# Down product of a mixture of experts with stationary weights, its rows turned back and scattered with an add

## The chip, the core and the metric

The kernel runs on one core of a Trainium2 chip. The metric is the device time of one execution in microseconds. Before the change it is 904.36 us, the median of 3 runs (904.23 to 906.01).

The core has five engines that run side by side, each from its own queue in order, and meet only at semaphores: TensorE (PE; its weight loads are shown as PEld), VectorE (DVE), ScalarE (ACT), GpSimd (POOL) and SyncE (SP), which issues plain transfers. POOL issues the indirect ones.

## The reference

A graph layer and a mixture of experts, both on 1250 rows of 512 numbers, each with a residual. Cut to the part that matters here:

```python
x = x + gnn(layernorm(x), src, dst, W1, b1, W2, b2)
xn = layernorm(x)
top_vals, top_idx = top_k(xn @ wg, 2)              # 16 experts, 2 per row
top_w = softmax(top_vals)
dense_w = sum(one_hot(top_idx, 16) * top_w[..., None])
for e in range(16):
    h = silu(xn @ w0[e]) * (xn @ w1[e])            # 512 -> 1024
    x = x + dense_w[:, e:e+1] * (h @ wo[e])        # 1024 -> 512
```

## The kernel before

The graph layer fills the first 445 us and is not touched. After it, the rows are sorted by expert into blocks of up to 224 slots (`SLOTS`; `P` = 128 and `SB` = 96 are its two parts). Here there are 16 blocks, one for each expert, in rising order of rows. `out` already holds the residual, and each block adds its share to it.

A matrix in float32 is split in two: `w_r`, the value rounded to float32r, and `w_l`, what is left, in bfloat16. `xT_r` and `xT_l` (the block's rows, turned), and `hT_r` and `hT_l` (its hidden values), are made likewise; `w_top` and `hT_top` read the upper halves of the rounded values as bfloat16. A product is three: rounded by rounded, left by rounded, and rounded by left.

For block b, PE (`expert`, L1454) does this:

- Gate and up, for four pairs p of 128 hidden columns each (`PAIRS`). Each pair is two groups, one for gate and one for up. A group is eight float32r matmuls over 224 columns (L1470) and sixteen bfloat16 ones over the block's own width (L1475 and L1477, whose width is in a register and which the profile shows as 128x0). The weights are stationary, the rows move.
- `turn_rows(b + 1)`: eight transposes (L1443, L1446) of the next block's gathered rows `grow` into PSUM banks 0 and 1.
- The down product, in four pieces: here the hidden values are stationary and 512 weight columns move (L1492, L1493, L1496), once for the first 128 rows and once for the other 96. The result has rows on partitions, in banks 6 and 7. Blocks of at most 128 rows skip the second part (`n_parts`); that is so for the first three.

ACT rounds (`round_weights`, L668, one piece of a matrix, six pieces a block), applies silu and rounds hidden values. DVE multiplies gate and up (`gated`, L1163), makes the rests of the weights (`rest_weights`, L1040) and of the hidden values (`rest_hidden`, L1169), and at the block's end multiplies the result by the row's share and adds the sums so far (L1188):

```python
V.scalar_tensor_tensor(new_sum[0:n, a, :], ps[0:n, 6 + a, :], share[0:n, a:a + 1], part_sum[0:n, a, :],
                       ALU.mult, ALU.add).then_inc(yb_done, 1)
```

POOL goes round once a block (L552): it takes the shares out of the gathered rows (`take_share`), gathers rows for the block after next (`fetch`, into the only `grow`, once `turn_rows` has read it), waits for DVE, scatters `new_sum` to `out` (`put_sums`, L536), waits for that to land (`sum_put`), and fetches the next block's sums (`fetch_sums`, L529 and L530). A row can occur in two blocks, so a fetch must not pass the scatter before it. `hold` (L501) is a tiny operation that carries a wait.

SP loads each weight piece, 1 MB, as soon as DVE has made the rest of the piece before it in the same buffer.

Of the kernel before, what the change touches and what calls it, by code (L numbers as in the profile page):

```python
# [27 lines left out]
P = 128  # L28
# [8 lines left out]
def gnn_moe_kernel(nc, x, src, dst, W1, b1, W2, b2, wg, w0, w1, wo, out):  # L37
# [45 lines left out]
    with ExitStack() as ctx:  # L83
# [96 lines left out]
        hT_l = at("hT_l", 181760, [P, MT, SLOTS], F32R)  # L180
# [3 lines left out]
        part_sum = at("part_sum", 51200, [P, 2, D])  # L184
        new_sum = at("new_sum", 55296, [P, 2, D])
# [40 lines left out]
        over_f = sb("over_f", [1, 32])  # L226
        width_f = sb("width_f", [1, 2, 32])
        ends_f = sb("ends_f", [1, 2])
        block_width = sb("block_width", [1, 32], I32)
        part_ends = sb("part_ends", [1, 2], I32)  # L230
# [6 lines left out]
        idx_sum = sb("idx_sum", [P, 4], I32)  # L237
# [79 lines left out]
        sum_idx, share_taken, share_ready = sem("sum_idx"), sem("share_taken"), sem("share_ready")  # L317
        sum_got, sum_put = sem("sum_got"), sem("sum_put")
# [101 lines left out]
        def _(pool):  # L420
# [104 lines left out]
            def fetch_sums(b):  # L525
                g.tensor_copy(idx_sum[:, :], idx_all[:, bass.ds(b, 1), :].rearrange("p o c -> p (o c)")).then_inc(sum_idx, 1)
                pool.wait_ge(sum_idx, b + 1)
# [18 lines left out]
            fetch_sums(0)  # L546
# [12 lines left out]
            put_sums(last_block)  # L559

        @block.scalar
        def _(act):
# [150 lines left out]
            def expert(b, last):  # L713
# [25 lines left out]
            act.wait_ge(sum_put, last_block * 32 + 32)  # L739
# [3 lines left out]
        def _(v):  # L743
# [12 lines left out]
            for j, (free, n) in enumerate(((any_free, 1), (any_taken, 1), (g_trans, 1), (yb_done, 2),  # L756
                                            (y_done, 1), (wo_used, 1), (yb_ps, 1), (rested[WOA], 1), (rested[WOB], 1), (z_ps, 1), (z_done, 2), (y_ps, 1))):
# [376 lines left out]
            V.tensor_copy(ends_f[0:1, 1:2], bef[0:1, 33:34])  # L1134
            V.tensor_scalar(width_f[0:1, 0, :], tokens_f[0:1, :], 0.5, 0.25, ALU.mult, ALU.add)
            then(V.tensor_scalar(over_f[0:1, :], tokens_f[0:1, :], float(P), None, ALU.is_gt))
            then(V.scalar_tensor_tensor(over_f[0:1, :], bidx[0:1, :], bef[0:1, 33:34], over_f[0:1, :], ALU.subtract, ALU.mult))
            then(V.tensor_reduce(ends_f[0:1, 0:1], over_f[0:1, :], AX_X, ALU.min))
            then(V.tensor_scalar(ends_f[0:1, 0:1], ends_f[0:1, 0:1], bef[0:1, 33:34], None, ALU.add))
            V.tensor_copy(part_ends[0:1, :], ends_f[0:1, :])  # L1140
# [31 lines left out]
            def expert(b, last):  # L1172
                for p, piece in enumerate((WOA, WOB, W0A, W1A)):
                    gated(b, p)
                    if piece in (WOA, WOB):
                        rest_weights(piece, b + 1)
                    elif not last:
                        rest_weights(piece, b + 2)
                    rest_hidden(b, p)
                if not last:  # L1180
                    take_xT(b + 1)
                    for piece in (W0B, W1B):
                        rest_weights(piece, b + 2)
                v.wait_ge(yb_ps, b + 2)
                v.wait_ge(share_ready, b + 1)
                v.wait_ge(sum_got, b * 32 + 32)
                for a, n in ((0, P), (1, SB)):
                    V.scalar_tensor_tensor(new_sum[0:n, a, :], ps[0:n, 6 + a, :], share[0:n, a:a + 1], part_sum[0:n, a, :],  # L1188
                                           ALU.mult, ALU.add).then_inc(yb_done, 1)

            with v.Fori(0, last_block) as b:
                expert(b, False)
            expert(last_block, True)

        @block.tensor
        def _(pe):
# [257 lines left out]
            def expert(b, n_parts):  # L1454
# [3 lines left out]
                for p in range(PAIRS):  # L1458
                    half = p // (PAIRS // 2)
                    if p % (PAIRS // 2) == 0:  # L1460
                        for piece in ((W0A, W1A), (W0B, W1B))[half]:
                            pe.wait_ge(rested[piece], b + 1)
                    pe.wait_ge(h_done, b * PAIRS + p + 1)
# [65 lines left out]
```

## Time and profile before

| what | us |
| --- | --- |
| median of 3 runs | 904.36 |
| the profiled execution | 911.61 |
| its span, first to last instruction | 909.8 |
| PE busy in it | 832.0 (91%) |
| DVE busy | 621.2 (68%) |
| ACT busy | 409.9 (45%) |
| POOL busy | 270.7 (30%) |
| all 16 DMA engines, mean rate | 155 GB/s |

A row of the timeline gives the start and the length in us, the engine, the line, the operation and its operands, how many like it were merged, and in brackets the idle time before it and what ended that. Matmuls are pipelined, and their ends are modelled, so the pitch between starts is what counts. A group's length is read as the distance from one start of L1470 to the next.

### The profile page before, as it was taken

The numbers are of one execution on the slowest core, as the hardware profiler recorded it, in microseconds if no ns is written. First come the engines' busy times: TensorE is split into PE (matmuls) and PEld (weight loads), VectorE is DVE, ScalarE is ACT, GpSimd is POOL, SyncE is SP. The second block draws the span as 40 slices with busy tenths as digits, with TensorE's granted clock in tenths as the row PEclk, the third lists the DMA queues.
The fourth block names the chain that finished last, engine by engine and source line by source line (L and its number), as shares of the span: only waits on it lengthen the run. The fifth ranks groups of instructions, "written<-read, shape, count | busy, mean of one in ns | idle before, by whom it ended". The sixth has DMA issues, their size and how long they took to land.

```text
span 909.8 us, 16937 instructions
## 1 busy us (share of the span) xinstructions
PE 832.0 (91%) x6316; PEld 685.2 (75%) x6333; DVE 621.2 (68%) x912; ACT 409.9 (45%) x579; POOL 270.7 (30%) x306
## 2 busy tenths in 40 slices
PE   1999989999999999985597979999999999999994
PEld 0667877777777777874496868888898888988892
DVE  6995466556666575878896876777866777666840
ACT  1733223334443353132285765555655557455630
POOL 4020010000000001330547857544545435253421
PEclk9999999999999999995699989999999999999997
DMA  4000200111110104433599878889777787778410
GB/s 136 1 2 6 88 1 1 46 46 46 46 46 0 46 0 158 150 122 99 190 383 385 280 232 280 272 271 300 250 264 248 267 287 249 248 258 291 135 37 20
DMA packets 74064, 140.74 MB, mean 155 GB/s; under 512 B 8330, under 2 KB 12758, under 8 KB 74036
## 3 DMA queue, kind: packets, MB, share of 16 engines
q1 hardware_dynamic: 66980, 119.85, 39.0%
q0 software_dynamic: 7056, 20.51, 6.6%
q8 instruction: 18, 0.29, 0.1%
q14 instruction: 10, 0.08, 0.0%
HBM read 130.03 MB, written 12.54 MB: 157 GB/s over the span
## 4 chain that ended last, share of the span: by engine, by line
PE 73%; DVE 10%; issue 7%; POOL 4%; DMA 3%; ACT 1%; POOLq 0%; SPq 0%; DVEq 0%; ACTq 0%
PE ps L1470 10%; PE ps L1356 7%; PE ps L1345 7%; PE ps L1475 6%; PE ps L1477 6%; PE ps L1257 5%; PE ps L1402 5%; PE ps L1492 4%; PE ps L1493 4%; PE ps L1496 4%; PE ps L1342 4%; PE ps L1359 3%; DMA out<-new_sum,idx_sum 2%; DVE slots L797 2%; PE ps L1387 1%
## 5 line engine op out<-in xcount | busy, mean ns | idle before, releaser
L1040 DVE TENSOR_TENSOR w_l<-raw,w_r 128x2048 bf16<-128x2048 f32 x96 | 217.9, 2284 | 0.7 <-ACT w_r L668 0.5
L668 ACT ACTIVATE w_r<-raw 128x2048 fp32r<-128x2048 f32 x96 | 181.3, 1907 | 0.5 <-DMA raw<-in_L_ffn_wo 0.4
L1470 PE MATMUL ps<-xT_r,w_r 128*128 128x224 f32 x1024 | 150.1, 290 | 15.2 <-DVE h_f L1163 10.8
L1475 PE MATMUL ps<-xT_l,w_r 128*128 128x0 bf16 x1024 | 157.4, 233 | 0.0
L1477 PE MATMUL ps<-xT_r,w_l 128*128 128x0 bf16 x1024 | 156.1, 234 | 0.0
L1470 PEld LDWEIGHTS ps<-xT_r,w_r 128*128 128x128 f32 x1024 | 129.0, 196 | 13.6 <-DVE h_f L1163 11.2
L1492 PE MATMUL ps<-w_r,hT_r 128*128 128x512 f32 x232 | 101.4, 437 | 0.2 <-DVE hT_l L1169 0.2
L1475 PEld LDWEIGHTS ps<-xT_l,w_r 128*128 128x128 bf16 x1024 | 97.6, 98 | 3.2
L706 ACT ACTIVATE sil<-ps 128x448 f32<-128x448 f32 x64 | 34.8, 544 | 143.4 <-PE ps L1477 143.4
L1477 PEld LDWEIGHTS ps<-xT_r,w_l 128*128 128x128 bf16 x1024 | 98.4, 98 | 0.1
L467 POOL TENSOR_TENSOR pow_out<-pow_in,minus_half 128x9 f32<-128x9 f32 (+1 forms) x11 | 18.7, 1698 | 264.6 <-DVE pow_in L1020 261.4
L1493 PE MATMUL ps<-w_r,hT_l 128*128 128x512 f32 x232 | 91.3, 394 | 0.0
L1163 DVE TENSOR_TENSOR h_f<-ps,sil 128x448 f32<-128x448 f32 x64 | 39.9, 623 | 71.8 <-PE ps L1477 71.8
L1356 PE MATMUL ps<-W_r,z_r 128*128 128x512 f32 x160 | 75.3, 471 | 2.9 <-DVE z_l L965 2.9
L651 ACT ACTIVATE z_f<-ps,b_now 128x256 f32<-128x256 f32 x80 | 37.8, 473 | 88.5 <-PE ps L1345 88.4
L1345 PE MATMUL ps<-agg_l,W_b 128*128 128x256 bf16 x320 | 75.0, 275 | 0.0
L1345 PE MATMUL ps<-agg_b,W_l 128*128 128x256 bf16 x320 | 74.2, 273 | 0.0
L973 DVE TENSOR_TENSOR yacc<-ps,yacc 128x512 f32<-128x512 f32 x80 | 54.5, 689 | 20.9 <-PE ps L1359 20.5
L1188 DVE SCALAR_TENSOR_TENSOR new_sum<-ps,share,part_sum 128x512 f32<-128x512 f32 (+1 forms) x32 | 22.5, 744 | 62.2 <-PE ps L1496 42.7
L1356 PE MATMUL ps<-W_r,z_l 128*128 128x512 f32 x160 | 63.8, 398 | 0.0
L1496 PE MATMUL ps<-w_l,hT_r 128*128 128x512 bf16 x232 | 61.3, 382 | 0.0
L1342 PE MATMUL ps<-agg_r,W_r 128*128 128x256 f32 x320 | 59.9, 308 | 0.9 <-DVE agg_l L956 0.9
(261 smaller groups left out, 1527.5 us busy)
## 6 DMA issues: line engine op xcount, KB each, us to landing
raw<-in_L_ffn_w SPq DMA_DIRECT2D x64, 1024.0 KB, 7.1
raw<-in_L_ffn_wo SPq DMA_DIRECT2D x32, 1024.0 KB, 6.1
raw<-in_L_gnn_W SPq DMA_DIRECT2D x16, 512.0 KB, 3.7
x_in<-in_x SPq DMA_DIRECT2D x1, 2304.0 KB
x_re<-in_x SPq DMA_DIRECT2D x9, 256.0 KB, 2.9
xn_rows<-xn SPq DMA_DIRECT2D x9, 256.0 KB, 2.1
out<-xt SPq DMA_DIRECT2D x9, 256.0 KB
grow<-xn_rows,idx_now POOLq DMA_INDIRECT x34, 6.6
```

What stands on the lines that cost most here:

```text
L668: s.activation(w_r[:, m, half, :], raw[piece][:, :], ACT.Copy).then_inc(rounded[piece], 1)
L973: V.tensor_tensor(yacc[:, t, :], ps[:, t % 4, :], yacc[:, t, :], ALU.add).then_inc(y_done, 1)
L1040: V.tensor_tensor(w_l[:, m, half, :], raw[piece][:, :], w_r[:, m, half, :].bitcast(F32), ALU.subtract).then_inc(rested[piece], 1)
L1342: T.matmul(ps[:, 4 + (c * HQ + h) % 4, 0:ZC], W1_r[:, k, cols], agg_r[:, k, nodes], start=k == 0, stop=False)
L1345: last = T.matmul(ps[:, 4 + (c * HQ + h) % 4, 0:ZC], w[:, k, cols], a[:, k, nodes], start=False, stop=k == KT - 1 and w is W1_l)
L1356: T.matmul(ps[:, t % 4, :], z[:, c % 2, h, a * P:(a + 1) * P], W2_r[:, h, :], start=h == 0 and z is z_r, stop=False)
L1470: T.matmul(into(j), w_r[:, mat, half, lo:lo + P], xT_r[:, k, :], start=j == 0 and k == 0, stop=False)
L1475: T.matmul(into(j).shape_from_register(wide), w_top[:, mat, half, 2 * lo + 1:2 * (lo + P):2], xT_l[:, k, :].shape_from_register(wide), sta ...
L1477: last = T.matmul(into(j).shape_from_register(wide), w_l[:, mat, half, lo:lo + P], xT_top[:, k, 1:2 * SLOTS:2].shape_from_register(every_o ...
L1492: T.matmul(ps[0:n, bank, :], hT_r[:, m, lo:lo + n], w_r[:, 2, half, cols], start=m == 0, stop=False)
L1493: T.matmul(ps[0:n, bank, :], hT_l[:, m, lo:lo + n], w_r[:, 2, half, cols], start=False, stop=False)
L1496: last = T.matmul(ps[0:n, bank, :], hT_top[:, m, 2 * lo + 1:2 * (lo + n):2], w_l[:, 2, half, cols], start=False, stop=m == MT - 1)
```

## The change

PE's down product now has the weights stationary and the hidden values moving, at block width for the bfloat16 matmuls. The result comes out turned, 512 outputs on partitions in four chunks. ACT copies it to `yT`, PE turns it back (`turn_y`) into banks 0 and 1 after the first pair of the next block, DVE multiplies it by the shares, and POOL scatters it with an add, so that no sums are fetched. The blocks of at most 128 rows have no shorter form of their own any more.

```diff
-        hT_l = at("hT_l", 181760, [P, MT, SLOTS], F32R)
+        hT_l = at("hT_l", 181760, [P, MT, SLOTS], BF16)
+        yT = at("yT", 51200, [P, KT, SLOTS])
...
-                g.indirect_dma_start(out=part_sum[:, 0, :], **rows_at(out, idx_sum, 0)).then_inc(sum_got, 16)
-                g.indirect_dma_start(out=part_sum[0:SB, 1, :], **rows_at(out, idx_sum, 1)).then_inc(sum_got, 16)
-
-            def put_sums(b):
+
+            def add_rows(b):
                 for a, n in ((0, P), (1, SB)):
                     pool.wait_ge(yb_done, b * 2 + 3 + a)
                     hold(2 + a)
-                    g.indirect_dma_start(out=out, out_offset=bass.IndirectOffsetOnAxis(ap=idx_sum[0:n, 2 + a:3 + a], axis=0),
-                                         in_=new_sum[0:n, a, :], in_offset=None, bounds_check=N - 1, oob_is_err=False).then_inc(sum_put, 16)
+                    g.indirect_dma_start(out=out, out_offset=bass.IndirectOffsetOnAxis(ap=idx_put[0:n, a:a + 1], axis=0),
+                                         in_=rows_out[0:n, a, :], in_offset=None, bounds_check=N - 1, oob_is_err=False,
+                                         compute_op=ALU.add).then_inc(rows_put, 16)
...
                 take_share(b + 1)
                 fetch(b + 2)
-                put_sums(b)
+                add_rows(b)
                 use_share(b + 1)
-                pool.wait_ge(sum_put, b * 32 + 32)
-                fetch_sums(b + 1)
+                pool.wait_ge(rows_put, b * 32 + 32)
+                aim(b + 1)
...
+                act.wait_ge(yb_ps, b + 2)
+                for i in range(2):
+                    last_copy = s.activation(yT[:, 2 * i:2 * i + 2, :], ps[:, 6 + i, 0:2 * SLOTS].rearrange("p (c n) -> p c n", c=2), ACT.Copy)
+                last_copy.then_inc(y_taken, 1)
...
+            def share_rows(b):
+                v.wait_ge(y_turned, b + 1)
                 v.wait_ge(share_ready, b + 1)
-                v.wait_ge(sum_got, b * 32 + 32)
+                v.wait_ge(put_idx, b + 1)
                 for a, n in ((0, P), (1, SB)):
-                    V.scalar_tensor_tensor(new_sum[0:n, a, :], ps[0:n, 6 + a, :], share[0:n, a:a + 1], part_sum[0:n, a, :],
-                                           ALU.mult, ALU.add).then_inc(yb_done, 1)
-
+                    V.tensor_scalar(rows_out[0:n, a, :], ps[0:n, a, :], share[0:n, a:a + 1], None, ALU.mult).then_inc(yb_done, 1)
+
+            step(0, 0)
             with v.Fori(0, last_block) as b:
...
+                for p in range(1, PAIRS):
+                    step(b, p)
+                take_xT(b + 1)
+                for piece in (W0B, W1B):
+                    rest_weights(piece, b + 2)
+                step(b + 1, 0)
+                share_rows(b)
...
+                    pair = [(c, m, m % (MT // 2) * D + c * P) for c in range(KT) for m in (2 * p, 2 * p + 1)]
+                    for c, m, lo in pair:
+                        T.matmul(into(c), w_r[:, 2, half, lo:lo + P], hT_r[:, m, :], start=c % 2 == 0 and m == 0, stop=False)
+                    for c, m, lo in pair:
+                        T.matmul(into(c).shape_from_register(wide), w_top[:, 2, half, 2 * lo + 1:2 * (lo + P):2],
+                                 hT_l[:, m, :].shape_from_register(wide), start=False, stop=False)
+                        last = T.matmul(into(c).shape_from_register(wide), w_l[:, 2, half, lo:lo + P],
+                                        hT_top[:, m, 1:2 * SLOTS:2].shape_from_register(every_other),
+                                        start=False, stop=c % 2 == 1 and m == MT - 1)
...
+            def rest(b):
+                for p in range(1, PAIRS):
+                    gate_and_up(b, p)
+                pe.wait_ge(yb_done, b * 2 + 2)
+                turn_rows(b + 1)
+                pe.wait_ge(y_taken, b + 1)
+                down(b)
+
+            def turn_y(b):
+                pe.wait_ge(y_taken, b + 2)
+                for c in range(KT):
+                    T.transpose(ps[:, 0, c * P:(c + 1) * P], yT[:, c, 0:P], ident[:, :])
+                for c in range(KT):
+                    last = T.transpose(ps[0:SB, 1, c * P:(c + 1) * P], yT[:, c, P:SLOTS], ident[:, :])
+                last.then_inc(y_turned, 1)
...
+            begin(0)
+            with pe.Fori(0, last_block) as b:
+                rest(b)
+                begin(b + 1)
+                turn_y(b)
+            rest(last_block)
+            turn_y(last_block)
```

Two places in the queues. First DVE, at the end of a block's turn of its loop; `raw_119` and `raw_120` are the second halves of gate and up, `raw_121` the first half of the down weights. Before:

```order
L1148 TENSOR_TENSOR xT_l<-ps,xT_r 128x4x128 [waits xT_round]
L1150 TENSOR_TENSOR xT_l<-ps,xT_r 128x4x96
L1040 TENSOR_TENSOR w_l<-raw_119,w_r 128x2048 [waits rounded2]
L1040 TENSOR_TENSOR w_l<-raw_120,w_r 128x2048 [waits rounded3]
L1186 ISA [waits share_ready,yb_ps]
L1188 SCALAR_TENSOR_TENSOR new_sum<-ps,share,part_sum 128x512 [waits sum_got]
L1188 SCALAR_TENSOR_TENSOR new_sum<-ps,share,part_sum 96x512
```

Now, the same place:

```order
L1041 TENSOR_TENSOR w_l<-raw_119,w_r 128x2048 [waits rounded2]
L1041 TENSOR_TENSOR w_l<-raw_120,w_r 128x2048 [waits rounded3]
L1156 ISA
L1158 TENSOR_TENSOR h_f<-ps,sil 128x448 [waits silu_done,u_ps]
L1041 TENSOR_TENSOR w_l<-raw_121,w_r 128x2048 [waits rounded4]
L1162 REGISTER_ALU
L1164 TENSOR_TENSOR hT_l<-h_f,hT_r 128x448 [waits h_round,h_done]
L1180 TENSOR_SCALAR rows_out<-ps,share 128x512 [waits put_idx,share_ready,y_turned]
L1180 TENSOR_SCALAR rows_out<-ps,share 96x512
```

The whole first step of the next block (`h_f`, a weight rest, `hT_l`) has moved ahead of the work on this block's result.

Second POOL, from the gather of its round to the round's end. Before:

```order
L512 DMA grow<-xn_rows,idx_now 128x528
L513 DMA grow<-xn_rows,idx_now 96x528
L534 ISA
L501 TENSOR_TENSOR held<-ones 128x1 [waits yb_done]
L536 DMA out<-new_sum,idx_sum 1250x512
L534 REGISTER_ALU
L501 TENSOR_TENSOR held<-ones 128x1 [waits yb_done]
L536 DMA out<-new_sum,idx_sum 1250x512
L523 COPY share<-share_next 128x2
L557 ISA
L526 ISA [waits sum_put]
L526 COPY idx_sum<-idx_all 128x4
```

And now:

```order
L510 DMA grow<-xn_rows,idx_now 128x528
L511 DMA grow<-xn_rows,idx_now 96x528
L530 ISA
L499 TENSOR_TENSOR held<-ones 128x1 [waits yb_done]
L532 DMA out<-rows_out,idx_put 1250x512
L530 REGISTER_ALU
L499 TENSOR_TENSOR held<-ones 128x1 [waits yb_done]
L532 DMA out<-rows_out,idx_put 1250x512
L521 COPY share<-share_next 128x2
L554 ISA
L524 ISA [waits rows_put]
L524 COPY idx_put<-idx_all 128x2
```

The round has the same order as before, with the same waits; the two fetches of sums that followed its last row are gone.

## Rows read from the trace of the kernel before

**Rows 1.** The page, part 4: the chain that ended last, by engine.

```profile
PE 73%; DVE 10%; issue 7%; POOL 4%; DMA 3%; ACT 1%; POOLq 0%; SPq 0%; DVEq 0%; ACTq 0%
```

**Rows 2.** Busy time by stretch: PE, PEld, DVE, ACT, POOL, then clock, DMA, GB/s.

```profile
487.00:500.00 13.00, 7.53 (x97) 7.18 (x96) 5.10 (x4) 3.08 (x3) 8.36 (x11) 0.91 1.05 383
749.00:778.00 29.00, 29.00 (x251) 24.96 (x251) 20.39 (x18) 16.16 (x16) 11.99 (x15) 1.00 0.77 260
```

**Rows 3.** Timeline of PE, blocks 4 to 15: start, us, engine, line, operation.

```profile
551.00 1.23 PE L1470 MATMUL ps<-xT_r,w_r 128*128 128x224 f32 x8
...
854.23 0.60 PE L1443 MATMUL ps<-ident,grow 128*128 128x128 f32 x4
...
854.94 0.48 PE L1492 MATMUL ps<-w_r,hT_r 128*128 128x512 f32 x1
...
862.33 1.04 PE L1496 MATMUL ps<-w_l,hT_r 128*128 128x512 bf16 x4
...
865.06 1.04 PE L1496 MATMUL ps<-w_l,hT_r 128*128 128x512 bf16 x4
865.75 1.23 PE L1470 MATMUL ps<-xT_r,w_r 128*128 128x224 f32 x8
868.31 1.13 PE L1470 MATMUL ps<-xT_r,w_r 128*128 128x224 f32 x8
870.76 1.13 PE L1470 MATMUL ps<-xT_r,w_r 128*128 128x224 f32 x8
```

**Rows 4.** Timeline of PE, blocks 0 to 2.

```profile
454.80 1.13 PE L1470 MATMUL ps<-xT_r,w_r 128*128 128x224 f32 x8
456.56 1.13 PE L1470 MATMUL ps<-xT_r,w_r 128*128 128x224 f32 x8
...
462.60 0.48 PE L1492 MATMUL ps<-w_r,hT_r 128*128 128x512 f32 x1
...
467.99 1.24 PE L1470 MATMUL ps<-xT_r,w_r 128*128 128x224 f32 x8
469.60 1.13 PE L1470 MATMUL ps<-xT_r,w_r 128*128 128x224 f32 x8
471.10 1.13 PE L1470 MATMUL ps<-xT_r,w_r 128*128 128x224 f32 x8
...
487.25 1.15 PE L1470 MATMUL ps<-xT_r,w_r 128*128 128x224 f32 x8 [0.16 <-issue]
489.07 1.13 PE L1470 MATMUL ps<-xT_r,w_r 128*128 128x224 f32 x8
...
500.75 2.05 PE L1470 MATMUL ps<-xT_r,w_r 128*128 128x224 f32 x8 [6.07 <-DVE h_f L1163]
```

**Rows 5.** Page line of ACT's silu; timeline of DVE at the end.

```profile
L706 ACT ACTIVATE sil<-ps 128x448 f32<-128x448 f32 x64 | 34.8, 544 | 143.4 <-PE ps L1477 143.4
...
897.54 1.41 DVE L1188 SCALAR_TENSOR_TENSOR new_sum<-ps,share,part_sum 128x512 f32<-128x512 f32 x2 [9.85 <-PE ps L1496]
```

**Rows 6.** DMA issues: count, and median us from issue to landing.

```profile
grow<-xn_rows,idx_now POOLq DMA_INDIRECT x34, 6.6
part_sum<-out,idx_sum POOLq DMA_INDIRECT x32, 5.6
out<-new_sum,idx_sum POOLq DMA_INDIRECT x32, 3.2
```

**Rows 7.** Timeline of POOL and of DVE, blocks 1 and 2.

```profile
471.75 0.20 POOL L501 TENSOR_TENSOR held<-ones 128x1 f32<-128x1 f32 x1 [2.15 <-DVE new_sum L1188]
...
479.07 3.89 POOL L536 DMA_INDIRECT out<-new_sum,idx_sum  x1 [0.16 <-issue]
479.31 2.28 DVE L1040 TENSOR_TENSOR w_l<-raw,w_r 128x2048 bf16<-128x2048 f32 x1
...
487.52 3.39 POOL L526 COPY idx_sum<-idx_all 128x4 int32 x1 [2.08 <-DMA out<-new_sum,idx_sum]
...
496.14 0.92 POOL L513 DMA_INDIRECT grow<-xn_rows,idx_now  x1 [0.30 <-issue]
```

More of the change, by code:

```diff
@@ L545, in _ @@
             pool.wait_ge(slots_ready, 2)
-            fetch_sums(0)
+            aim(0)
             pool.wait_ge(blocks_ready, 1)
@@ L1133, in _ @@
             then(V.scalar_tensor_tensor(tokens_f[0:1, :], bidx[0:1, :], -float(SLOTS), tokens_f[0:1, :], ALU.mult, ALU.add))
[L1134 to L1140, printed above, removed]
+            then(V.tensor_scalar(width_f[0:1, 0, :], tokens_f[0:1, :], 0.5, 0.25, ALU.mult, ALU.add))
             then(V.tensor_scalar(width_f[0:1, 1, :], width_f[0:1, 0, :], ROUND, None, ALU.add))
@@ L1170, in rest_hidden, with step @@
                                 ALU.subtract).then_inc(h_split, 1)
[L1172 to L1184, printed above, removed]
+            def step(b, p, last=False):
+                gated(b, p)
+                if p < 2:
+                    rest_weights((WOA, WOB)[p], b + 1)
+                elif not last:
+                    rest_weights((W0A, W1A)[p - 2], b + 2)
+                rest_hidden(b, p)
+            def share_rows(b):
+                v.wait_ge(y_turned, b + 1)
                 v.wait_ge(share_ready, b + 1)
-                v.wait_ge(sum_got, b * 32 + 32)
+                v.wait_ge(put_idx, b + 1)
                 for a, n in ((0, P), (1, SB)):
-                    V.scalar_tensor_tensor(new_sum[0:n, a, :], ps[0:n, 6 + a, :], share[0:n, a:a + 1], part_sum[0:n, a, :],
-                                           ALU.mult, ALU.add).then_inc(yb_done, 1)
+                    V.tensor_scalar(rows_out[0:n, a, :], ps[0:n, a, :], share[0:n, a:a + 1], None, ALU.mult).then_inc(yb_done, 1)
+            step(0, 0)
             with v.Fori(0, last_block) as b:
-                expert(b, False)
-            expert(last_block, True)
+                for p in range(1, PAIRS):
[6 more added lines that the diff above has]
+            for p in range(1, PAIRS):
+                step(last_block, p, True)
+            share_rows(last_block)
         @block.tensor
@@ L1452, in _, with gate_and_up, begin @@
             wide, every_other = T.shape_register(0), T.shape_register(1)
-            def expert(b, n_parts):
+            def gate_and_up(b, p):
+                half = p // (PAIRS // 2)
+                if p % (PAIRS // 2) == 0:
+                    for piece in ((W0A, W1A), (W0B, W1B))[half]:
+                        pe.wait_ge(rested[piece], b + 1)
+                pe.wait_ge(h_done, b * PAIRS + p + 1)
+                for mat, bank, done in ((0, 2, g_ps), (1, 4, u_ps)):
+                    into = lambda j: ps[:, bank + p % 2, j * SLOTS:(j + 1) * SLOTS]
+                    first_col = lambda j, k: k * HM + (2 * p + j) * P % HM
+                    for j in range(2):
+                        for k in range(KT):
+                            lo = first_col(j, k)
+                            T.matmul(into(j), w_r[:, mat, half, lo:lo + P], xT_r[:, k, :],
+                                     start=j == 0 and k == 0, stop=False)
+                    for j in range(2):
+                        for k in range(KT):
+                            lo = first_col(j, k)
+                            T.matmul(into(j).shape_from_register(wide), w_top[:, mat, half, 2 * lo + 1:2 * (lo + P):2],
+                                     xT_l[:, k, :].shape_from_register(wide), start=False, stop=False)
+                            last = T.matmul(into(j).shape_from_register(wide), w_l[:, mat, half, lo:lo + P],
+                                            xT_top[:, k, 1:2 * SLOTS:2].shape_from_register(every_other),
+                                            start=False, stop=j == 1 and k == KT - 1)
+                    last.then_inc(done, 1)
+            def begin(b):
                 width = pe.value_load(block_width[0:1, bass.ds(b, 1)], min_val=NARROW, max_val=SLOTS)
```

70 lines of the change are left out of this document (16 added, 54 removed).

## The prediction

> **What bounds the kernel now.** I read the chain of waits first: PE holds 73% of it [rows 1], so the end moves when PE's stream gets shorter or an idle hole in it closes. The busy time by stretch then tells two kinds of expert block apart [rows 2]: in 749 to 778 us PE is busy for all 29.00 of 29.00 us, in 487 to 500 us for 7.53 of 13.00. The timeline of PE gives both their prices.
>
> In the steady part, blocks 4 to 14, PE never waits: eleven blocks from 551.00 to 865.75 us [rows 3] are 314.75 us, 28.61 each. The down product is four pieces of 2.73 us (862.33 to 865.06), 10.92; the eight transposes of the gathered rows take 0.71 (854.23 to 854.94). The other 16.98 us are eight groups of gate and up, 2.12 on average. A group is eight float32r matmuls of 224 columns and sixteen bfloat16 ones at the block's width, so it grows with the block: 1.76 us in block 0 [rows 4], 2.45 in block 15 [rows 3].
>
> In the early part PE waits. Blocks 2 and 3 last from 487.25 to 551.00 us, 63.75 us. The group at 500.75 us sat idle for 6.07 us before it [rows 4], waiting for DVE, which waited for the fetched sums: POOL's round (scatter, its landing, sums, next gather) is longer there than a narrow block.
>
> **The change part by part.** Forecast against the profiled execution, 911.61 us (span 909.8); the median of the runs shown is 904.36, and I take the same microseconds off it.
>
> *Down product.* Per block 96 matmuls in place of 48 or 24: 32 float32r of 224 columns and 64 bfloat16 at block width, in the order of gate and up, with the same weight shapes and the same strided operands. That is exactly four groups, so its price stands in the trace. Steady blocks: 4 x 2.12 = 8.49 in place of 10.92, minus 2.43. Block 15: 9.80 for 10.92, minus 1.1. The first three blocks computed only 128 rows, 24 matmuls, 5.39 us (462.60 to 467.99, [rows 4]). Block 0 now pays 4 x 1.76 = 7.04, plus 1.65; block 1, at 1.50 (469.60 to 471.10), plus 0.6.
>
> *Turning y back.* Eight more float32 transposes a block, all with 128 moving columns where four of the known ones have 96: between 0.71 and 0.95 (0.71 x 128/112 = 0.81, or the same with each hand-over twice); I take 0.8. They wait for ACT's copies, which have two groups (over 4 us) to finish in: nothing added. Steady: 2.43 - 0.8 = 1.63 for eleven blocks, minus 17.9. Block 15: minus 0.3. Blocks 0 and 1 together: plus 1.65 + 0.6 + 0.2 (block 1's turning, less a short wait for DVE that it hides) = plus 2.45.
>
> *ACT and DVE.* Two copies of 128x448 on ACT, 0.54 each [rows 5], while ACT would have waited for the next gate result; behind them stands only that gate, due two microseconds later. DVE's two scalings take the place of two multiply-adds (1.41 us for both, [rows 5]) but stand behind the first step of the next block. DVE holds 20.39 us of work in a block of 29 [rows 2], and will in one of 27: no cost in the steady part; if that cover went, 1.4 us a block, 15 in all. SP's queue issues the same loads after the same DVE steps; its rate rises from 260 to about 275 GB/s (260 x 28.6 / 27.0), against 383 that it has reached [rows 2].
>
> *POOL and the sums.* The two fetches of sums go, so DVE's wait for them goes. What is late next is the gather. A scatter that adds is in no row. Its time to landing is bounded below by the plain scatter, 3.2 us from issue, and above by a fetch of the rows plus that scatter, 5.6 + 3.2 = 8.8 [rows 6]: plus 0 to plus 5.6. I take plus 3, nearest to the fetch alone. The Trainium skill (Collectives: The Full Stack, The bandwidth ceiling) says that an add in the transfer reads two sources and halves the rate; as an estimate, twice 3.2 is 6.4, which would be plus 3.2. No run here shows it yet.
>
> *Blocks 2 and 3.* Without any wait they would take 12 x 1.82 + 0.71 + 0.8 = 23.35 (1.82 is 487.25 to 489.07) and, at about 1.95 a group (between 1.82 and 2.12), 24.9: together 48.3, so 15.5 us could go. How much stays is decided by POOL's round. Before, from the hold at 471.75 to the landed scatter at 487.52 is 15.8 us, from there to the end of the gather's issue at 497.06 another 9.5, of which some 2.3 were the two fetch issues [rows 7]. Now the first scaling comes 1.65 (longer block 0) + 3.3 (the step in front of it, 2.28 of it in row 479.31) later, at 476.7. Then 476.7 + 15.8 + 3 (adding) + 7.2 = 502.7, and a gather that lands 5.6 us after its issue has ended (6.6 from issue, [rows 6]) at 508.3. PE wants it after the eight groups of block 2: 487.25 + 2.45 + 14.6 + 0.8 = 505.1. That is a wait of 3 us; but between 490 and 499 DVE stood idle in the old run and will not now, and POOL is held up while DVE works: the scatter issue at 479.07 lasted 3.89 us across DVE's 479.31 operation, where an issue with DVE idle takes 0.92 [rows 7]. Two such holds more make 10. I take 9, plus 1.5 for the matmuls after the hole, which run slower at first (eight of them took 2.05 at 500.75, and 1.13 at 469.60, [rows 4]). So 15.5 - 10.5 = 5.0 us go; the bounds are 15.5 and minus 2.
>
> On that hold the Trainium skill (SBUF — State Buffer, Who interferes with whom) says that a DVE operation with two SBUF inputs collides with GpSimd's reads, and infers that descriptor generation is spared. The 3.89 us row says that the indirect issues are not. By the page the wait would be about 3 us and the total 6 us lower; I go by the row.
>
> *Tail.* After the last matmul: copies 1.0, transposes 0.8, two hand-overs more at about 0.35 each: plus 2.5, and the adding scatter's plus 3.
>
> *Sum:* -17.9 - 0.3 + 2.45 - 5.0 + 2.5 + 3.0 = -15.3. Profiled: 911.61 - 15.3 = 896.3. Timed: 904.36 - 15.3 = 889.
>
> **Rivals.**
>
> *A. The adding scatter makes POOL's round the bound; slower.* In a steady block (27.0 us after the change) the scalings end 9.4 us after the block's start (4.2 for two groups, then the step and the scalings). Plus 15.8 to landing, plus 7.2 to the gather's issue, plus 5.6: 38. PE wants the gather at 27.0 + 17.0 + 0.8 = 44.8. The slack is about 7 us, and this mechanism decides from an adding scatter 7 us slower than a plain one; every microsecond beyond that then stands in some twelve blocks. At plus 9: 889 + 6 + 24 = 919. For it: one hold of DVE more in each stretch, and no row with an add in the transfer. Against: the fetch that does the same reads takes 5.6.
>
> *B. The early wait eats what the early blocks give.* POOL's round in blocks 1 to 3 runs to its upper end and the adding scatter to plus 5.6: wait 16, tail 2.6 more: 889 + 7 + 2.6 = 899. For it: what held the issue at 479.07 [rows 7] comes back with each weight piece, so POOL gets gaps only. In 487 to 500 us the transfers also fill the 16 DMA engines (share 1.05, 383 GB/s [rows 2]).
>
> *C. No early wait, and the add is free.* 889 - 10.5 + 1.5 - 3 = 877. For it: a plain scatter landed in 3.2 us at the median while the sums took 5.6 [rows 6], so a write may hide its read. Against: the 3.89 us row. The Trainium skill's inference on the lock, above, would lead here.
>
> *D. The new down product does not run like gate and up,* because its weight loads can't be hidden behind its moving rows. Then the 1.63 us per block shrink or vanish: at 0.1 us more for each of the 32 float32r matmuls, 3.2 us a block, 51 in all: about 940. Against it: the same loads and the same moving widths stand in the groups of rows 3.
>
> **How the numbers follow.** The forecast with its own range 881 to 897: 0.66. B, 897 to 903.5: 0.10. C, below 881: 0.09. A: 0.12, D: 0.03. The range from 876 to 904 leaves out A, D and the lower end of C, under 2 in 10. A change under 0.2% (1.8 us) can't be told from none here. Slower by more: A and D, 0.15. Within: the upper end of B, 0.03. Faster: the rest, 0.82.
>
> **What would show it.** In the profile after: down pieces of 2.1 us on average against 2.73, and 1.5 to 1.8 in the first three blocks; a steady block near 27.0 us with PE busy throughout; eight transposes of y in 0.8 us after the second group, with no idle time in front of them; one hole of about 9 us in PE in block 2, ended by the gather, and none in block 3; no DVE wait for a fetch. From PE's last matmul to the last landing some 5.5 us more than before. The forecast is wrong if the adding scatter lands more than 10 us after its issue, if holes of PE come back in blocks 4 to 14, or if the new groups of the down product are longer than those of gate and up in the same block.

## The result, and the profile after

The changed kernel takes 885.06 us (median of 4 runs, 882.45 to 886.52) where the kernel before takes 905.18: a ratio of 0.9759, with a 95% interval of 0.973 to 0.9788. Its profiled execution took 884.73 us (span 883.0). The forecast was 889, with its own range from 881 to 897.

The chain of waits by engine, which was [rows 1], no longer reads as a PE chain:

```profile
PE 38%; issue 19%; POOL 16%; DMA 13%; DVE 9%; ACT 2%; POOLq 2%; SPq 0%; DVEq 0%; ACTq 0%
```

This chain is followed back from the last instruction to what released it. Here it runs from the last scatter back through POOL's rounds and the landings between them. That doesn't say that PE waits for them; whether it does is in the busy time by stretch, with the columns of [rows 2]:

```profile
487.00:500.00 13.00, 12.61 (x165) 12.40 (x166) 12.46 (x11) 9.81 (x12) 10.46 (x10) 1.00 1.04 384
750.00:778.00 28.00, 28.00 (x307) 27.72 (x308) 20.39 (x19) 17.31 (x19) 14.75 (x16) 1.00 0.83 260
```

In 487 to 500 us PE is now busy for 12.61 of 13.00 us, where it was for 7.53. In the steady stretch it never waits, as before. The timeline of PE has the rows that answer to [rows 3, 4]:

```profile
443.91 2.05 PE L1466 MATMUL ps<-xT_r,w_r 128*128 128x224 f32 x8 [2.26 <-DVE xT_l L1145]
...
468.75 1.15 PE L1466 MATMUL ps<-xT_r,w_r 128*128 128x224 f32 x8
...
488.93 1.15 PE L1466 MATMUL ps<-xT_r,w_r 128*128 128x224 f32 x8 [0.39 <-issue]
...
506.94 0.55 PE L1446 MATMUL ps<-ident,grow 96*128 96x96 f32 x4 [2.07 <-DMA grow<-xn_rows,idx_now]
507.27 1.52 PE L1493 MATMUL ps<-hT_r,w_r 128*128 128x224 f32 x8
...
512.50 1.13 PE L1493 MATMUL ps<-hT_r,w_r 128*128 128x224 f32 x8
...
541.34 1.15 PE L1466 MATMUL ps<-xT_r,w_r 128*128 128x224 f32 x8
...
745.50 1.13 PE L1493 MATMUL ps<-hT_r,w_r 128*128 128x224 f32 x8
747.67 1.13 PE L1493 MATMUL ps<-hT_r,w_r 128*128 128x224 f32 x8
...
758.61 0.60 PE L1515 MATMUL ps<-ident,yT 128*128 128x128 f32 x4
759.05 0.60 PE L1517 MATMUL ps<-ident,yT 128*96 128x128 f32 x4
...
838.54 1.13 PE L1466 MATMUL ps<-xT_r,w_r 128*128 128x224 f32 x8
...
869.57 0.26 PE L1497 MATMUL ps<-hT_r,w_l 128*128 128x0 bf16 x1
```

The reader is to see the block starts: 443.91, 468.75, 488.93, then 541.34 for block 4 and 838.54 for block 15. Eleven steady blocks take 297.20 us, 27.02 each. A down piece is 747.67 - 745.50 = 2.17 us, as long as the gate and up groups beside it. The transposes of y have no idle time in front of them. The one hole left is 2.07 us, ended by the gather.

POOL in the round that leads to that hole (block 1's), and the tail:

```profile
476.41 0.19 POOL L499 TENSOR_TENSOR held<-ones 128x1 f32<-128x1 f32 x1 [7.83 <-DVE rows_out L1180]
477.22 4.01 POOL L532 DMA_INDIRECT out<-rows_out,idx_put  x1 [0.62 <-issue]
...
483.73 4.41 POOL L532 DMA_INDIRECT out<-rows_out,idx_put  x1 [0.16 <-issue]
487.63 4.67 POOL L521 COPY share<-share_next 128x2 f32<-128x2 f32 x1
492.97 0.18 POOL L524 COPY idx_put<-idx_all 128x2 int32 x1 [0.67 <-DMA out<-rows_out,idx_put]
...
498.53 3.05 POOL L511 DMA_INDIRECT grow<-xn_rows,idx_now  x1 [0.30 <-issue]
...
875.57 1.45 POOL L532 DMA_INDIRECT out<-rows_out,idx_put  x1 [0.16 <-issue]
880.03 0.20 ACT L741 ACTIVATE table_load<-dinv 128x1 f32<-128x1 f32 x1 [9.19 <-DMA out<-rows_out,idx_put]
```

ACT's last operation waits for the last landing, so it dates it: 880.03 - 875.57 = 4.46 us after the issue, with no weight loads beside it. The plain scatter of the kernel before took 903.34 - 900.58 = 2.76 us there:

```profile
900.58 0.95 POOL L536 DMA_INDIRECT out<-new_sum,idx_sum  x1 [0.16 <-issue]
903.34 0.20 ACT L740 ACTIVATE table_load<-dinv 128x1 f32<-128x1 f32 x1 [16.38 <-DMA out<-new_sum,idx_sum]
```

So the add costs 1.7 us of landing there. In the round of block 1, among weight loads, it costs less: from the second issue to the landing are 9.24 us (483.73 to 492.97), where the plain scatter took 8.45 [rows 7]. The medians over a whole execution don't price the add. For the adding scatter they are 4.6 us (in the run `add_alone`) to 6.6 us (`share_first`); for the plain one they are 3.2 [rows 6], but 6.9 in the second profile of the same kernel (`before_again`).

### The profile page after: what moved, and what is told of

Read it like the earlier page. It is cut to its first block, busy times and chain, and to the rows that moved or that the text cites. A ratio compares the mean times of both kernels' runs of the same rounds, so it can differ in the third digit from the quotient of the medians.

```text
span 883.0 us, 18833 instructions
## 1 busy us (share of the span) xinstructions
PE 814.3 (92%) x7260; PEld 723.7 (82%) x7301; DVE 619.6 (70%) x907; ACT 425.9 (48%) x611; POOL 265.0 (30%) x274
## 3 DMA queue, kind: packets, MB, share of 16 engines
q0 software_dynamic: 6544, 13.18, 6.5%
HBM read 122.69 MB, written 12.54 MB: 153 GB/s over the span
## 4 chain that ended last, share of the span: by engine, by line
PE 38%; issue 19%; POOL 16%; DMA 13%; DVE 9%; ACT 2%; POOLq 2%; SPq 0%; DVEq 0%; ACTq 0%
DMA out<-rows_out,idx_put 13%; PE ps L1356 7%; PE ps L1345 7%; POOL held L499 6%; PE ps L1257 5%; PE ps L1402 5%; PE ps L1342 4%; PE ps L1359 3%; DVE slots L798 2%; POOL idx_now L507 2%; POOL grow L511 2%; POOL idx_put L524 1%; POOL share_next L517 1%; POOL out L532 1%; POOL grow L510 1%
## 5 line engine op out<-in xcount | busy, mean ns | idle before, releaser
L1466 PE MATMUL ps<-xT_r,w_r 128*128 128x224 f32 x1024 | 146.6, 286 | 2.8 <-DVE xT_l L1145 2.3
L1466 PEld LDWEIGHTS ps<-xT_r,w_r 128*128 128x128 f32 x1024 | 125.9, 194 | 1.4 <-issue 0.7
L499 POOL TENSOR_TENSOR held<-ones 128x1 f32<-128x1 f32 x65 | 60.9, 937 | 102.7 <-DVE rows_out L1180 100.0
L1495 PE MATMUL ps<-hT_l,w_r 128*128 128x0 bf16 x512 | 78.1, 232 | 0.0
L1497 PE MATMUL ps<-hT_r,w_l 128*128 128x0 bf16 x512 | 77.4, 233 | 0.0
L1493 PE MATMUL ps<-hT_r,w_r 128*128 128x224 f32 x512 | 73.3, 286 | 0.0
L1493 PEld LDWEIGHTS ps<-hT_r,w_r 128*128 128x128 f32 x512 | 63.0, 194 | 0.0
```

What stands on the lines that cost most here:

```text
L499: g.tensor_tensor(held[:, c:c + 1], ones[:, 0:1], ones[:, 0:1], ALU.mult)
L1466: T.matmul(into(j), w_r[:, mat, half, lo:lo + P], xT_r[:, k, :], start=j == 0 and k == 0, stop=False)
L1493: T.matmul(into(c), w_r[:, 2, half, lo:lo + P], hT_r[:, m, :], start=c % 2 == 0 and m == 0, stop=False)
L1495: T.matmul(into(c).shape_from_register(wide), w_top[:, 2, half, 2 * lo + 1:2 * (lo + P):2], hT_l[:, m, :].shape_from_register(wide), start ...
L1497: last = T.matmul(into(c).shape_from_register(wide), w_l[:, 2, half, lo:lo + P], hT_top[:, m, 1:2 * SLOTS:2].shape_from_register(every_other),
```

## The experiments

Times of before are medians of the runs on the same chip, 906.22 us for the first four, 906.27 for the next four, 906.48 for the last.

**add_alone.** The kernel before, with the adding scatter as its only change.

```diff
-g.indirect_dma_start(out=part_sum[...], **rows_at(out, idx_sum, a)).then_inc(sum_got, 16)   # both
-in_=new_sum[0:n, a, :], ...)
+in_=new_sum[0:n, a, :], ..., compute_op=ALU.add)
-v.wait_ge(sum_got, b * 32 + 32)
+v.wait_ge(sum_idx, b + 1)
-V.scalar_tensor_tensor(new_sum[...], ps[0:n, 6 + a, :], share[...], part_sum[...], ALU.mult, ALU.add)
+V.tensor_scalar(new_sum[...], ps[0:n, 6 + a, :], share[...], None, ALU.mult)
```

> The kernel before, with its old down product, and the adding scatter alone: no sums are fetched, DVE multiplies by the shares and POOL scatters with an add. Theory (the early wait was DVE's wait for the fetched sums): the holes of 6.07 and 4.73 us in blocks 2 and 3 and the slow matmuls behind them go, blocks 2 and 3 take about 48 us where they took 63.75, the tail grows by the adding landing, 4.44 - 2.74 = 1.7 us, plus 0.5 for the longer issues; steady blocks stay at 28.6. Median 905.2 - 15 + 2 = 892, between 889 and 895. Rival (the wait goes only because the changed kernel does its scaling later, behind the next block's first step): blocks 2 and 3 keep most of their holes, median 899 to 906.

Measured: 902.48 us, ratio 0.9943 (0.9923 to 0.9964). The theory fell, and the time is in the rival's range. DVE's wait is gone, but PE then stands before the gathered rows, and blocks 2 and 3 still take 57.01 us (486.16 to 543.17):

```profile
503.96 1.12 PE L1441 MATMUL ps<-ident,grow 128*128 128x128 f32 x4 [3.14 <-DMA grow<-xn_rows,idx_now]
507.61 0.90 PE L1444 MATMUL ps<-ident,grow 96*128 96x96 f32 x4 [2.54 <-DMA grow<-xn_rows,idx_now]
515.98 1.24 PE L1468 MATMUL ps<-xT_r,w_r 128*128 128x224 f32 x8
```

After that wait the granted clock is 0.65 in 507 to 516 us. One wait took the place of another; what this kernel gains lies mostly behind the last landing (below).

**stationary_alone.** The changed kernel with the old sums: two fetches a block, the multiply-add, the plain scatter.

```diff
+g.indirect_dma_start(out=part_sum[...], **rows_at(out, idx_put, a)).then_inc(sum_got, 16)   # both, in aim
-v.wait_ge(put_idx, b + 1)
+v.wait_ge(sum_got, b * 32 + 32)
-V.tensor_scalar(rows_out[...], ps[0:n, a, :], share[...], None, ALU.mult)
+V.scalar_tensor_tensor(rows_out[...], ps[0:n, a, :], share[...], part_sum[...], ALU.mult, ALU.add)
-..., compute_op=ALU.add)
+...)
```

> The changed kernel with its stationary down product and turn_y, but with the old sums: two fetches a block, a multiply-add on DVE, a plain scatter. Theory 1 (the early gain is the fetch that went): steady blocks 27.0, tail 2.2 us shorter than in the changed kernel, holes of some 11 us back in blocks 2 and 3: median 885.1 - 2.2 + 11 = 894. Theory 2 (the fetch is hidden, because the scaling stands two groups and a step later and the sums have that time to land): one hole of 2 to 4 us more in block 2, tail 2.2 us shorter: median 883 to 887, the same as the changed kernel, and the adding scatter by itself is worth nothing once the product is turned.

Measured: 886.69 us, ratio 0.978 (0.9754 to 0.9805). Theory 2 holds, with one hole, of the size it gave, and blocks 2 and 3 at 541.82 - 488.65 = 53.17 us. DVE, for which PE waits in the row below, has itself waited for the fetched sums:

```profile
503.38 1.52 PE L1469 MATMUL ps<-xT_r,w_r 128*128 128x224 f32 x8 [2.86 <-DVE h_f L1160]
```

So nearly all of the gain is the down product's new form: the ratio of the changed kernel, 0.9759 (0.973 to 0.9788), can't be told from this one. It shortens the steady blocks, and by moving the scaling two groups and a step later it also hides all but 2.86 us of the fetch that made the early wait. The adding scatter's longer tail and what it saves behind the last instruction (last section) nearly cancel.

**share_first.** DVE's scaling of block b ahead of the first step of block b + 1.

```diff
-                step(b + 1, 0)
                 share_rows(b)
+                step(b + 1, 0)
```

> The changed kernel with DVE's scaling of block b moved ahead of the first step of block b+1. Theory (the hole of 2.07 us that is left in block 2 is POOL's round, and it starts when the scaling ends): the scaling starts at about 472.7 us in place of 475.59, the round ends 2.9 us earlier, the hole closes and with it 1.5 us of slow matmuls behind it; steady blocks stay at 27.0: median 885.1 - 3.5 = 881.6. Rival 1 (POOL's issues are stretched by DVE's weight rests for as long as these run, wherever the round starts): the round ends where it did, median 885. Rival 2 (the wait for the turned result now stands in front of a weight rest, so loads and PE come late): 3 us or more a block in the first blocks, median above 888.

Measured: 881.03 us, ratio 0.9706 (0.9678 to 0.9733). The theory holds. The transposes that waited 2.07 us now start without a wait:

```profile
504.41 0.60 PE L1443 MATMUL ps<-ident,grow 128*128 128x128 f32 x4
504.85 0.49 PE L1446 MATMUL ps<-ident,grow 96*128 96x96 f32 x4
```

**full_width.** The down product's bfloat16 matmuls over all 224 columns.

```diff
-T.matmul(into(c).shape_from_register(wide), w_top[...], hT_l[:, m, :].shape_from_register(wide), ...)
+T.matmul(into(c), w_top[...], hT_l[:, m, :], ...)
-T.matmul(into(c).shape_from_register(wide), w_l[...], hT_top[:, m, 1:2 * SLOTS:2].shape_from_register(every_other), ...)
+T.matmul(into(c), w_l[...], hT_top[:, m, 1:2 * SLOTS:2], ...)
```

> The changed kernel with the bfloat16 matmuls of the down product over all 224 columns, not over the block's own width. Theory (the steady gain is the block width, not the exchange of stationary and moving operand): every down piece costs what it costs in block 15, 2.45 us; against the groups of each block that is 25.8 us more over 16 blocks, less up to 3.6 us for the hole in block 2 which a longer block covers: median 907 to 911, slower than the kernel before. Rival (the bfloat16 matmuls are limited by their weight loads, so the width is worth little): down pieces stay near 2.1, median 885 to 893.

Measured: 905.42 us, ratio 0.9983 (0.9965 to 1.0001). The price is 20.4 us, a little under the theory's lower end, and the rival is out: the pieces are 2.47 us long.

```profile
795.07 1.13 PE L1493 MATMUL ps<-hT_r,w_r 128*128 128x224 f32 x8
797.54 1.13 PE L1493 MATMUL ps<-hT_r,w_r 128*128 128x224 f32 x8
```

Without the cut to the block's width the whole change gives nothing that can be measured: blocks 4 to 14 take 312.73 us (548.24 to 860.97), 28.43 each. The exchange of operands pays because the rows are then the moving side, and the moving side can be cut.

**before_again.** The kernel before, for a second profile.

> The kernel before, unchanged, for a second profile: the first one took 911.61 us where the median of 19 runs is 906.2. Theory (the early holes vary with where POOL's slow issues fall): steady blocks again 28.6, blocks 2 and 3 some 4 to 6 us shorter than 63.75, so that the changed kernel's 52.41 is a gain of 6 to 7 and not of 11.3. Rival (the execution lost its time elsewhere, at the start of block 0 or behind the last landing): blocks 2 and 3 again 63 to 64.

Measured: 906.64 us (span 904.9). The theory holds:

```profile
486.50 1.15 PE L1470 MATMUL ps<-xT_r,w_r 128*128 128x224 f32 x8
...
499.98 2.05 PE L1470 MATMUL ps<-xT_r,w_r 128*128 128x224 f32 x8 [6.04 <-DVE h_f L1163]
...
524.84 1.15 PE L1470 MATMUL ps<-xT_r,w_r 128*128 128x224 f32 x8 [1.66 <-DVE h_f L1163]
...
544.18 1.24 PE L1470 MATMUL ps<-xT_r,w_r 128*128 128x224 f32 x8
```

Blocks 2 and 3 take 57.68 us, not the 63.75 of [rows 3, 4]. The first hole is the same as in [rows 4]; the second, of 4.73 us in the first profile, is 1.66 here. What differs on the way to it is POOL's second scatter issue of block 2, 3.88 us long in the first profile and 0.95 in this one:

```profile
506.91 3.88 POOL L536 DMA_INDIRECT out<-new_sum,idx_sum  x1 [0.16 <-issue]
...
506.14 0.95 POOL L536 DMA_INDIRECT out<-new_sum,idx_sum  x1 [0.16 <-issue]
```

DVE started a weight rest 0.24 us after the start of either, so what decides whether an issue is held stays open. Blocks 4 to 14 take 316.64 us (to the start of block 15 at 860.82) against 314.75, with one wait of 1.48 us in block 6.

**one_input.** DVE's weight rest with one operand in SBUF. It leaves out the subtraction of the rounded weight, so it isn't a kernel to use.

```diff
-V.tensor_tensor(w_l[:, m, half, :], raw[piece][:, :], w_r[:, m, half, :].bitcast(F32), ALU.subtract)
+V.tensor_scalar(w_l[:, m, half, :], raw[piece][:, :], 1.0, 0.0, ALU.mult, ALU.add, accum_out=total[...])
```

> The changed kernel with DVE's weight rest made from one input (the raw weight, rounded to bfloat16, and its sum written out), so that DVE reads one operand from SBUF; it leaves out the subtraction of the rounded weight. Theory (an operation of DVE with two SBUF inputs holds POOL up): the scatter issues of block 1 fall from 4.01 and 4.41 us to 1.6, POOL's share copies from 4.67 and its holds from 2.9 us to about 0.2, the gather lands before PE wants it and the hole of 2.07 us goes: median about 881.5. Rival (these long issues come from DMA engines that are full then, or from POOL's own work): they stay at 4 us, median 885.

Measured: 880.94 us, ratio 0.9706 (0.9678 to 0.9735). The theory holds. DVE's operation lasts as long as before (2.278 us against 2.28), and the hole is gone. PE at the second half of block 2's transposes, then POOL at the same place as above:

```profile
504.90 0.49 PE L1447 MATMUL ps<-ident,grow 96*128 96x96 f32 x4
...
477.44 1.64 POOL L533 DMA_INDIRECT out<-rows_out,idx_put  x1 [0.61 <-issue]
...
479.46 1.71 POOL L533 DMA_INDIRECT out<-rows_out,idx_put  x1 [0.17 <-issue]
480.66 0.72 POOL L522 COPY share<-share_next 128x2 f32<-128x2 f32 x1
485.86 0.18 POOL L525 COPY idx_put<-idx_all 128x2 int32 x1 [4.49 <-DMA out<-rows_out,idx_put]
...
489.83 0.94 POOL L512 DMA_INDIRECT grow<-xn_rows,idx_now  x1 [0.30 <-issue]
```

Against the rows of the changed kernel above: 4.01 to 1.64, 4.41 to 1.71, 4.67 to 0.72, 3.05 to 0.94 us, with the transfers as full as there (share 1.05 in 487 to 500 us).

**pool_late.** POOL's round made longer, by an operation that lasted 11.81 and 12.54 us in the first two rounds and 10.56 in the others.

```diff
+                g.tensor_tensor(pause[:, :], ones[:, 0:64], ones[:, 0:64], ALU.pow)
                 take_share(b + 1)
                 fetch(b + 2)
```

> The changed kernel with an operation of about 12 us (powers of ones, 128x64) on POOL at the head of each of its rounds, before the gather. Theory (the slack of the steady round is what the trace of the changed kernel shows, gather landed at 762.7 us and wanted at 772.6, 10 us): the steady blocks wait some 2 us each, block 2 some 12: 885 + 12 + 11 x 2 = 919. Rival 1 (slack of 7 us, as forecast): 885 + 12 + 11 x 5 = 952. Rival 2 (the round takes the delay up in its own waits, since the scatters wait for DVE anyway): only blocks 1 to 3 are late, 885 + 12 = 897.

Measured: 928.91 us, ratio 1.0251 (1.0216 to 1.0286), between the theory and rival 1. Block 2 waits 8.64 us, and waits come back in the steady part:

```profile
509.83 1.12 PE L1445 MATMUL ps<-ident,grow 128*128 128x128 f32 x4 [8.64 <-DMA grow<-xn_rows,idx_now]
...
590.69 0.66 PE L1445 MATMUL ps<-ident,grow 128*128 128x128 f32 x4 [0.88 <-DMA grow<-xn_rows,idx_now]
594.80 0.55 PE L1448 MATMUL ps<-ident,grow 96*128 96x96 f32 x4 [3.45 <-DMA grow<-xn_rows,idx_now]
```

From 551 to 912 us PE is busy for 338.07 of 361 us. The waits of some 4 us stand in every second block, with less than 1 us in between. Over eleven gathers the 22.9 us of idle time are 2.1 each, so as an estimate some 8.5 of the 10.56 us were slack on average. The total grew by 44 us and not by the 29 by which these waits exceed the changed kernel's. The rest goes with slower matmuls behind the waits: the granted clock is 0.96 over that stretch, against 1.00, which as an estimate is 14 us of the 361.

**combined.** share_first, the turning of y signalled in two halves, and for the last block alone fetched sums and a plain scatter.

```diff
+                    v.wait_ge(y_turned, b * 2 + 1 + a)        # before each scaling
...
+            fetch_last(last_block)
+            add_rows(last_block, True)                        # without compute_op
```

> The changed kernel with three edits: the scaling of block b ahead of the next block's first step; the turning of y signalled in two halves, so that the first scaling starts after four transposes; and for the last block alone the sums fetched early and a plain scatter. Theory: 881.0 of the first edit alone, less 4.46 - 2.77 = 1.7 us for a last landing without an add and 0.5 for its shorter issues, less 0.4 for the earlier first scaling: 878.5. Rival (the fetch of the last sums and its hold take POOL's time before the last block's end, or the halves cost DVE a wait in each block): 881 to 884.

Measured: 882.03 us, ratio 0.9722 (0.9695 to 0.9748): the rival's time, by another way than it gave. The tail did shrink (from the start of the scaling to the last landing 5.8 us against 8.0). But 1.1 us more pass behind the last instruction (3.85 against 2.77), and the hole in block 2 is back. Both issues of the gather lie across a weight rest of DVE, from 493.95 and from 497.22, each 2.28 us long:

```profile
493.63 3.52 POOL L511 DMA_INDIRECT grow<-xn_rows,idx_now  x1 [0.32 <-issue]
497.46 3.39 POOL L512 DMA_INDIRECT grow<-xn_rows,idx_now  x1 [0.31 <-issue]
...
506.25 0.55 PE L1460 MATMUL ps<-ident,grow 96*128 96x96 f32 x4 [2.52 <-DMA grow<-xn_rows,idx_now]
```

**gather_first, gather_halves, gather_share.** POOL takes the shares and issues the next gather before it waits for the scatter to land; then the same with y signalled in halves; then also with the scaling first.

```diff
                 take_share(b + 1)
                 fetch(b + 2)
+                pool.wait_ge(rows_put, b * 32)
+                aim(b)
                 add_rows(b)
                 use_share(b + 1)
-                pool.wait_ge(rows_put, b * 32 + 32)
-                aim(b + 1)
```

> The changed kernel with POOL's round in another order: the shares are taken and the next gather is issued before POOL waits for the scatter to land, and not behind that wait. Theory (the hole of block 2 is the gather's, and 5 us of the way to it are the landing of a scatter that the gather doesn't need): the gather is issued 4 to 5 us earlier than at 497.19 and lands before PE wants it at 504.7, so the hole and the slow matmuls behind it go, as in the run with the scaling first: median 885.1 - 3.7 = 881.4. Rival (POOL is then stretched by DVE's weight rests at the new place, as in the combined run, whose two gather issues took 3.52 and 3.39 us): 884 to 886.

> The same order of POOL, and the turning of y signalled in two halves, so that the first scaling starts after four transposes. Theory: 881.4 less the 0.44 us that the combined run showed between ACT's copies and DVE (2.16 to 1.72 us) = 881.0. Rival: the second signal and wait cost as much in each block as they save in the last, 881.4 or more.

> Both of the last run's edits and the scaling ahead of the next block's first step. Theory (with the gather early there is no hole left to close, the two edits for the same hole don't add): 881.0, the same as the run before within 0.7. Rival (they add, because other small waits go): 879 or less.

Measured: 881.36 us, ratio 0.9719 (0.9695 to 0.9742); 881.07, 0.9712 (0.969 to 0.9735); 881.12, 0.9713 (0.9691 to 0.9736). The times are those of the theories, but gather_first's mechanism is only half right:

```profile
495.22 1.05 POOL L510 DMA_INDIRECT grow<-xn_rows,idx_now  x1
496.57 0.94 POOL L511 DMA_INDIRECT grow<-xn_rows,idx_now  x1 [0.30 <-issue]
```

The gather was to be issued 4 to 5 us earlier than at 497.19. It is issued 2.0 us earlier, and 1.2 of these are block 2's own earlier start (487.76 against 488.93). In the changed kernel POOL had stood only 0.67 us for the landing (row 492.97 above), since the long copy of the shares ran meanwhile. The larger part is that the second issue lasts 0.94 us in place of 3.05, and PE goes through without a wait for the gather. The edits for the one hole don't add. These versions and share_first beat the kernel before and can't be told from each other. Their medians are some 4 us under the changed kernel's, and their intervals just overlap with its (0.973 to 0.9788).

**unused_fetch.** The changed kernel with the two fetches of sums back on POOL, unused, and DVE waiting for them.

```diff
+g.indirect_dma_start(out=part_sum[...], **rows_at(out, idx_put, a)).then_inc(sum_got, 16)   # both, in aim
-v.wait_ge(put_idx, b + 1)
+v.wait_ge(sum_got, b * 32 + 32)
```

> The changed kernel with the two fetches of sums put back on POOL, but not used: the scatter still adds, DVE still only scales, and waits for the fetch as before the change. From the last shown instruction to the end of the span the runs with 32 fetches have 6.4 to 6.5 us, those without 3.0. Theory 1 (the fetches themselves cost that at the end): 6.4 here too, and with the issues (2.3 us of POOL a round) and the landing in blocks 1 to 3, 885.1 + 3.4 + 2 to 4 = 890.5 to 892.5. Theory 2 (the scatter without an add costs it): 3.0 here, 887 to 889.

Measured: 890.67 us, ratio 0.982 (0.9791 to 0.9849), in the range of theory 1. PE waits 4.08 us in block 2 for DVE, which waits for the fetch. From the end of the last shown instruction to the end of the span pass 5.0 us: more than the changed kernel's 2.8, less than the 6.3 of the kernel before. So neither theory's figure there (6.4 and 3.0) is right: of the 3.5 us between the two kernels the fetches make 2.2, and the other 1.3 stay open.

## Why the prediction was right, and where it was not

**The steady blocks, right.** Forecast 27.0 us a block, and measured 27.02 in place of 28.61. -17.9 was forecast, and 314.75 - 297.20 = 17.55 measured. The down pieces cost what gate and up cost, the turning 0.8 us. full_width adds what the forecast only implied: the block width is 1.41 of the 1.59 us. Block 15: -0.3 forecast, -0.36 measured. The transfers did not get denser, as forecast: 256 GB/s over these blocks, against 257 before, because the fetched sums went too: the indirect transfers of the whole execution moved 13.18 MB, for 20.51 before.

**Blocks 2 and 3, the right size from two wrong numbers.** Forecast -5.0 from 63.75 us; measured 52.41, which is -11.3 against that profile and -5.3 against the second one. The wait in block 2 was put at 9 us and was 2.07. The step that failed is "Two such holds more make 10": one more was on the way, the gather's second issue (3.05 us for 0.92). The plain sum below it, a wait of 3 us, was near, and in part by luck. From the hold at 476.41 to the end of the gather's issue at 501.58 are 25.2 us, forecast 26.0; but to the scatter's landing they are 16.6 and not 15.8 + 3, since the add cost 0.8 us there, and from there 8.6 and not 7.2. On the other side the profile of before had a second hole 3.1 us longer than in before_again, with slow matmuls behind it, so less was there to gain than 15.5 us. That the two errors cancel, and the sum came near, is luck.

**What the scatter does, wrong.** The prediction tied the early gain to the fetch that goes. add_alone and stationary_alone show otherwise: without the fetch but with the old down product and order the gather is late instead, and with the fetch but the new form and order the hole is 2.86 us. That it is the later scaling in that form which gives the sums their time to land is argued from these two.

**The hold, right in kind.** That DVE's two-input operation holds up POOL's indirect issues was argued from one row [rows 7]; one_input shows it, though not every issue that lies across such an operation is held (0.95 us in before_again). The Trainium skill (SBUF — State Buffer, Who interferes with whom) has the collision of two SBUF inputs with GpSimd's reads, and POOL's 4.67 us copy agrees; its inference that descriptor generation is spared does not, since the issues fall from 4.01 to 1.64 us. The wait that would follow from the page, 3 us, was nearer all the same, because the round before the change already had most of these holds in it (issues of 3.43 and 3.89 us) and so had the plain sum. Without them the same round is 11 us shorter: in one_input it takes 14.1 us from the hold to the end of the gather's issue.

**Blocks 0 and 1.** +2.45 forecast, +3.8 measured (45.02 us against 41.21). The down products cost what they should; but block 0 starts 1.8 us sooner after its rows are turned (4.86 us after the first transposes against 6.65) and spends 1.0 of this at the low clock: in 444 to 450 us the granted clock is 0.52, near 1.2 GHz, after which it is 1.00, and the first two groups take 6.27 us for 5.25. What made PE wait there before, 4.2 us with the releaser "issue", is gone in every run with the new form and stays in add_alone. That it was the branch over two loops is argued only.

**The tail.** +5.5 forecast, +4.3 measured from the last matmul to the last landing (869.83 to 880.03, against 897.40 to 903.34): the hand-overs 2.1 for 2.5; the adding scatter's landing 1.7 and its issues 0.5 for 3.0. So the 3.0 was near for the last block, but in block 1's round the landing grew by 0.8 us only. What the Trainium skill (Collectives: The Full Stack, The bandwidth ceiling) states of the add, two source reads and half the rate, it states of a ReduceScatter. Carried over to this scatter it would make a landing twice as long. Here it is 4.46 / 2.76 = 1.6 times for the last one, and 9.24 / 8.45 = 1.1 times among weight loads.

**Not in the sum at all:** 3.5 us behind the last shown instruction (next section but one). With the 1.2 us that the tail came out shorter this is 4.7, about the 4.8 us by which the medians moved more than forecast (905.18 - 885.06 = 20.1, for 15.3); the other deviations are in the sum below.

**The sum.** Against before_again the profiled execution is 906.64 - 884.73 = 21.9 us shorter: the start of block 0 -1.4 (445.31 to 443.91), blocks 0 and 1 +3.8, blocks 2 and 3 -5.3, blocks 4 to 14 -19.4, block 15 -0.4, tail +4.3, behind the last instruction -3.5.

**The rivals.** A's threshold of 7 us was near: pool_late puts the slack at some 8.5 us, and the adding scatter used 0.8 to 1.7 of it where it can be compared like with like. B and C were the early wait at its two ends; it came out nearer to C. D is out, by the pieces of 2.17 us.

## What to carry to other kernels

A matmul whose moving side is the side with few valid rows can be cut to their number, and that can be worth more than the transposes it asks for; price the new groups from equal groups in the same trace. When a wait goes, ask what is next on the same chain of hand-overs, and look whether merely moving the waiting step later would have hidden it. Before a stretch with waits is used as a baseline, profile it twice: the steady part nearly repeats (314.75 and 316.64 us here), the stretch with waits may not (63.75 and 57.68).

## What the runs showed that was not expected

From the end of the last shown instruction to the end of the span pass 6.24 to 6.28 us in the three profiles with fetched sums and plain scatters (before, before_again, stationary_alone), 5.0 with unused fetches, 3.85 in combined, which fetches for one block, and 2.8 in the other nine. No engine shows work there. That the fetches make a part of it is shown by unused_fetch; so indirect transfers that nobody waits for at the end can still cost microseconds of the execution. What is done in that time, and what makes the rest, is open.

A wait costs more than its length: after the 2.07 us hole two down pieces took 512.50 - 507.27 = 5.23 us where the next takes 1.82, with a granted clock of 0.76 in 506 to 513 us, between the levels of 1.2 and 2.4 GHz.
